# Early-fusion block: both halves of a scan block's input products before the transposes, and block 3's decays before block 2's

**Trace summary.** How to read it: one execution, slowest core, us unless ns; L and a number is a source line. 1 busy time by engine, 2 the same in 40 slices (tenths; PEclk the granted TensorE clock), 3 DMA queues, 4 the chain that set the end, 5 groups by cost and what they waited for, 6 DMA issues and landing times. The chain is left out here.

```text
span 107.4 us, 2329 instructions; the slowest of 8 cores (106.3 to 107.4 us)
## 1 busy us (share of the span) xinstructions
PE 92.8 (86%) x860; PEld 64.3 (60%) x860; DVE 78.7 (73%) x136; ACT 73.7 (69%) x184; POOL 64.9 (60%) x63
## 2 busy tenths in 40 slices
PE   5998779989899799998999878858997699999890
PEld 2357665554448557784666756636664477868580
DVE  0001269599999986989999999998999952467721
ACT  4000477779499999999997999999960012775640
POOL 8501931430299999996666999999999900400000
DMA  3989820059500000297200000000000000000002
GB/s 78 206 229 283 204 64 25 15 121 346 234 6 0 0 6 5 78 262 283 79 3 0 6 0 0 0 6 0 0 0 6 0 0 0 0 6 0 0 6 69
DMA packets 3420, 7.05 MB, mean 66 GB/s; under 512 B 1248, under 2 KB 2275, under 8 KB 3152
## 3 DMA queue, kind: packets, MB, share of 16 engines
q1 hardware_dynamic: 3296, 6.81, 22.2%
q10 hardware_dynamic: 112, 0.09, 0.3%
HBM read 6.68 MB, written 0.21 MB: 64 GB/s over the span
## 5 line engine op out<-in xcount | busy, mean ns | idle before, releaser
L683 DVE TENSOR_TENSOR_SCAN hs<-dA,ps 128x456 f32<-128x456 f32 x48 | 49.2, 1084 | 2.2 <-ACT dA L410 1.4
L357 POOL TENSOR_TENSOR hc<-hs,cbc 128x912 f32<-128x912 f32 (+1 forms) x26 | 46.3, 1823 | 3.9 <-DVE dtu L719 2.8
L410 ACT ACTIVATE dA<-dt,negA 128x226 f32<-128x226 f32 x96 | 37.2, 474 | 1.1 <-DVE dt L666 0.5
L845 PE MATMUL ps<-D,early 57*128 57x228 f32 x192 | 30.3, 393 | 3.6 <-DVE hs L683 2.3
L845 PE MATMUL ps<-c,hc 64*114 64x64 f32 (+1 forms) x360 | 21.2, 226 | 4.1 <-POOL hc L357 3.6
L845 PEld LDWEIGHTS ps<-c,hc 64*114 64x114 f32 (+1 forms) x360 | 17.1, 132 | 12.0 <-POOL hc L357 8.3
L845 PEld LDWEIGHTS ps<-D,early 57*128 57x128 f32 x192 | 14.6, 186 | 8.0 <-DVE hs L683 4.9
L845 PE MATMUL ps<-warm 128*128 128x512 bf16 (+1 forms) x42 | 12.4, 417 | 1.3 <-POOL warm L295 1.3
L343 POOL TENSOR_TENSOR D<-eye,bT 128x456 f32<-128x456 f32 x8 | 7.8, 975 | 7.8 <-DVE dtu L670 6.2
L845 PEld LDWEIGHTS ps<-warm 128*128 128x128 bf16 x42 | 4.1, 113 | 6.0 <-issue 4.2
L437 ACT ACTIVATE sq<-cenA 96x228 f32<-96x228 f32 x2 | 0.7, 386 | 9.5 <-DVE cenA L608 9.5
(11 more groups left out here) (169 smaller groups left out, 134.1 us busy)
## 6 DMA issues: line engine op xcount, KB each, us to landing
cbc<-c_rows SPq DMA_DIRECT2D x2, 1368.0 KB, 8.5
cbc<-c_rows SPq DMA_DIRECT2D x2, 456.0 KB, 5.0
early<-in_wtok SPq DMA_DIRECT2D x2, 288.0 KB, 4.6
win<-in_win SPq DMA_DIRECT2D x2, 288.0 KB, 6.5
wqk<-in_wqk SPq DMA_DIRECT2D x1, 312.0 KB
wout<-in_wout SPq DMA_DIRECT2D x1, 288.0 KB, 6.2
c<-in_c SPq DMA_DIRECT2D x1, 262.0 KB, 6.1
early<-in_pat SPq DMA_DIRECT2D x1, 216.0 KB, 3.1
```

What stands on the lines that cost most here:

```text
L357: gp.tensor_tensor(o.rearrange("p (b n t) -> p b n t", b=n, t=T), x.rearrange("p (b n t) -> p b n t", b=n, t=T), c, ALU.mult).then_inc(s[" ...
L410: ac.activation(dst[:, n, :, lo:hi], bt(dt[:, d, i, :])[:, :, lo:hi], ACT.Exp, scale=negA[:, d, i, q * STATES + n:q * STATES + n + 1]).the ...
L683: ve.tensor_tensor_scan(o, a, b_, 0.0, op0=ALU.mult, op1=ALU.add).then_inc(s["hs"], 1)
L845: return pe.matmul(o, w, x, start=start, stop=stop, **kw)
```

**Starting point.**

| what | us |
|---|---|
| time before, median of 2 runs | 109.03 (109.02 to 109.04) |
| the profiled execution's own time | 109.22 |
| its span, slowest core (of 106.3 to 107.4) | 107.4 |
| PE busy in the span | 92.8 (86%) |
| DVE (VectorE) busy | 78.7 (73%), of which the 48 scans 49.2, and 2.2 idle before them |
| ACT (ScalarE) busy | 73.7 (69%) |
| POOL (GpSimd) busy | 64.9 (60%), of which the products hc 46.3, and 3.9 idle before them |

**Reference program.**

```python
def step(h, inp):
    u_t, dt_t, B_t, C_t = inp
    dA = jnp.exp(dt_t[..., None] * A)                            # 384 channels x 16 states
    h = h * dA + dt_t[..., None] * B_t[:, None, :] * u_t[..., None]
    y = jnp.einsum('bdn,bn->bd', h, C_t)
    return (h, y)
...
x_dbl = jnp.einsum('bdl,cd->bcl', xc, x_proj_w)                  # gives dt_r, B, C
dt = jax.nn.softplus(jnp.einsum('brl,dr->bdl', dt_r, dt_w) + dt_b[None, :, None])
...
out = out_f + out_r[:, :, ::-1]
```

**Modification.**

`inputs_second` of a block moves from the beginning of the next round to the round of its `inputs_first`, behind it and ahead of the transposes `add_first` that wait for GpSimd; `add_second` of block m-3 moves from before the wait for `hs` to between the two. `x_proj` of the second direction moves ahead of round 5's `add_first`. On ScalarE the decays of block 3 come before the wait for the third transposed input (`turn` at 3), and those of block 2 after it; VectorE's wait for `dA` counts by the new order.

```diff
+DECAYS = (0, 1, 3, 2) + tuple(range(4, BLOCKS))
...
             decay(1, range(2, STATES))
+            decay(DECAYS[2])
             ac.wait_ge(s["turn"], 3)
             ac.activation(dtuT[:, 0, 2, :], bank(TURN, 128, B * 128, 256), ACT.Copy).then_inc(s["dT2"], 1)
-            for m in range(2, BLOCKS):
+            for m in DECAYS[3:]:
                 decay(m)
...
-                ve.wait_ge(s["dA"], STATES * (m + 1))
+                ve.wait_ge(s["dA"], STATES * (DECAYS.index(m) + 1))
...
             for m in range(BLOCKS):
                 if m:
-                    inputs_second(m)
-                    if m >= 3:
-                        add_second(m - 3)
...
                     pe.wait_ge(s["hs"], 2 * m)
                 if m + 1 < BLOCKS:
                     inputs_first(m + 1)
+                if m >= 3:
+                    add_second(m - 3)
+                if m + 1 < BLOCKS:
+                    inputs_second(m + 1)
+                if m == PE_AT["x_proj"]:
+                    pe.wait_ge(s["dT1"], 1)
+                    x_proj(1, TURN)
                 if m == PE_AT["dt_proj"]:
...
                 if 2 <= m < BLOCKS - 1:
                     add_first(m - 2)
-                if m == PE_AT["x_proj"]:
-                    pe.wait_ge(s["dT1"], 1)
-                    x_proj(1, TURN)
```

**Forecast.** VectorE's scans were taken to pace the loop and GpSimd its end; GpSimd's start, with the softplus 0.35 us or a little more earlier, gave 109.03 - 0.4 = 108.6 us, range 107.6 to 109.2.

**After the run.** The kernel now needs 2.1% more time.

The changed kernel takes 112.07 us (median of 11 runs), beside 109.61 us for the kernel before in the same series (10 runs). The ratio is 1.0212, 95% interval 1.016 to 1.0264: slower, where 108.6 us had been forecast; whether by more than 2% the interval leaves open. The profiled execution took 112.02 us.

What follows compares the result with a forecast made beforehand.

Steps and rivals of the forecast that it cites:

- The exponential of the softplus comes 0.3 to 0.4 us sooner: ScalarE's exponential, behind TensorE's x_proj and dt_proj, comes near 44.9 us, so VectorE's softplus step gains that, not 1.2 us.
- the rival's step: TensorE's dt_proj, behind block 7's inputs and transposes, comes later, the exponential by 0.5 us; end 109.5 us; no separate chance.
- ScalarE's idle 1.35 us takes block 3's decays, and what is behind comes about 1.2 us earlier: On ScalarE, about 1.5 us of decays fill the idle time; SiLU and block 6's decays come earlier; VectorE's 1.36 us wait goes.
- VectorE's 2.44 us of idle time is the most there is to win, and it only moves: VectorE's four loop waits, 1.36 + 0.24 + 0.37 + 0.47 us, bound the gain; about 1.5 us reappears at the softplus step.
- GpSimd carries the end, so the 0.47 us return little: GpSimd, busy from about 58 to 85.9 us, sets the end; removing VectorE's late wait helps little; gain is GpSimd's 0.35 us earlier start.

Runs made afterwards that it cites:

- the filled kernel: The changed kernel plus ten small bf16 products of zeros on TensorE before round 9's wait for the scans: ratio 0.9989 (0.9958 to 1.002), 109.36 us.
- round 9 alone changed: The kernel before with only block 9's second half inputs right behind its first and block 6's second transposes behind the wait: ratio 1.0006, 109.47 us.

**Why the prediction was wrong.**

**The main cause, shown.** 108.6 us were forecast (107.6 to 109.2) and 112.07 measured, beside 109.61 before. The change made the granted TensorE clock fall to half on some of the eight cores in every execution (3 to 8 of them), and the kernel ends with the slowest. Moving the input products ahead took work out of the thin stretch at 46 to 50 us (small products of zeros, one-column variance products, transposes), and TensorE's wait for the scans in round 9 grew from 0.31 to 0.97 us. Behind it the clock was 1.2 instead of 2.4 GHz for some 7 us on four cores of the profiled run. Such a core took 41.65 us from VectorE's softplus step near 46 us to the gating product zT behind the scans, a core at full clock 39.37: 2.28 us. With ten small products of zeros in that wait, and the changed order otherwise untouched, no core's clock fell and the kernel took 0.9989 of before (0.9958 to 1.002), where the change alone takes 1.0212. The decays' order is not the cause: TensorE's part alone took 1.029.

**How 0.7 us of idle time turned into 2 us.** At half clock the gate product took 2.69 us instead of 1.55, and in TensorE's order the transposes of dt*u for the second direction stand behind it. On the core at half clock ScalarE waited for them at this row, where on the core at full clock it did not wait:

```profile
56.25 0.38 ACT L524 ACTIVATE early<-ps 128x256 f32<-128x256 f32 x1 [2.59 <-PE ps L1104]
```

The decays queue behind that copy, and the scans waited 0.43, 0.38, 1.54 and 0.21 us for inputs and decays.

**The step that failed most** is one that was not written: the sum took TensorE's durations as given. All eight clocks stood at 1.0 before, and I had counted for each move what TensorE does earlier, but not what it then does not do while it waits. The runs show the price: a wait of 0.97 us instead of 0.31, a gate product of 2.69 us instead of 1.55, and 2.28 us on the core. The Trainium skill, "TensorE: Matmul & The Clock Gate", section "HAM oscillation — how this bites in real kernels", tells of matmul bursts that restart at the low clock after waits for data. The trace agrees in part: the slow products stand behind a wait, but on the four cores they began 0.1 to 1.6 us after it had ended. The page's example has DMA waits of 3 to 5 us; here 0.97 us was the longest in the stretch, and 0.44 us did it when only round 9 was put back, with thin work around it. By the page alone I would not have expected a fall; the measurement decides.

**"The exponential of the softplus comes 0.3 to 0.4 us sooner"**, and the end with it. Wrong in sign: this step fails even on the cores that kept their clock. x_proj, which makes dt_r, B and C for the second direction, began at 39.10, as said (39.0), beside 39.09 before (these times are of core 3 after the change and of core 4 before, whose first scans begin within 0.03 us of each other). But from its end to the transposes of B, which stand ahead of dt_proj, there were two half inputs with a set of transposes between them before (1.26 us); now the set that x_proj had passed comes first, then both halves of block 7 with another set between them (1.56 us). The prediction had not priced these one by one. dt_proj's last part, behind both halves of block 8, began at 44.49 instead of 44.08, and the exponential at 45.57 instead of 45.24: 0.33 us later. That was the rival's step ("pushed behind block 7's inputs, by 0.5 us"). With rounds 7 to 9 put back in the old order the softplus step came 0.6 us earlier than in the changed kernel, counted from the first scan, which shows what those halves cost the chain. At full clock the gating product came 0.3 us later than before, where 0.35 to 0.4 sooner was forecast.

**ScalarE's idle 1.35 us takes block 3's decays, and what is behind comes about 1.2 us earlier.** Right as far as block 6: its decays began at 38.16 instead of 39.61, and the wait of 1.36 us for them went. The copy `rows` behind them came 0.6 us sooner (0.7 said). What was missed is that ScalarE now waits for x_proj ahead of that copy; before it did not (first row before, second after, core 3):

```profile
41.12 0.34 ACT L484 ACTIVATE rows<-ps 44x228 f32<-44x228 f32 x1
```

```profile
40.49 0.36 ACT L486 ACTIVATE rows<-ps 44x228 f32<-44x228 f32 x1 [0.72 <-PE ps L847]
```

Block 7's decays queue behind the copy, and the scans waited 0.48 us for them.

**"VectorE's 2.44 us of idle time is the most there is to win, and it only moves".** The sum is right as a bound, and the idle time moved even more fully than said. The waits of 1.36, 0.24 and 0.37 us turned into 0.48 and 1.89 us (1.5 was said for the second, none for the first); 2.37 us in all on a core at full clock. The wait of 0.47 us near 73 us did go. The bound held for gains only: it said nothing of new idle time, and a core at half clock got 2.56 us of it.

**"GpSimd carries the end, so the 0.47 us return little".** Right. At full clock the scans ended 0.7 us earlier, and VectorE's last product grew from 2.35 to 3.10 us, so that the gating product started at 85.75 against 85.69. It ran alongside GpSimd's last products, which ended at 85.06 before (the 85.9 of the prediction is the end of two small operations behind them) and, counted from the first scan, 0.3 us later after the change. The Trainium skill, "SBUF — State Buffer", section "SBUF: two separate sides", says that VectorE and GpSimd share a port pair as an exclusive lock, which an operation of VectorE with two SBUF inputs needs too when GpSimd's reads SBUF; the trace fits that, with the product ending some 0.5 to 0.7 us behind GpSimd's last, but no run took GpSimd away.

**Why the first attempt to undo it failed.** With only round 9 put back the kernel took 1.0365 of before: TensorE now ran dry for 0.44 us in round 8, and on four of the six cores that fell the clock fell there. With six more products of zeros at that place the ratio was 1.0074 (1.0027 to 1.0121), and the runs of this one program that kept all clocks took 109.03 to 109.42 us, those that lost one to three 110.47 to 112.32 us. The reason for the moving gap: from the last dt_proj to the scans that round 9 waits for, ScalarE and VectorE take 5 us (44.08 to 49.04 before, 44.49 to 49.37 after). What TensorE has to do in them is what keeps it busy, and the change took a half input (0.44 us) and a set of transposes (0.24 us) out: 0.31 + 0.68 = 0.99, measured 0.97.

**Left open.** Which of the cores lose the clock differs from run to run; in the profiled run all eight had the same idle time, 0.97 to 0.98 us, and four fell; nothing in the records says why. With rounds 7 to 9 put back in the old order one of 80 core spans had a lowered clock and the gating product came as early as before, but the kernel took 1.0054 (1.0015 to 1.0093); on three of its cores the span ended 3.9 to 4.1 us after the last copies began, against 2.8 to 2.9, and no run tried why. Apart from the clock the traces show the 0.3 us that the gating product comes later; the times cannot tell it from nothing (0.9989, 0.9958 to 1.002, with the gap filled).

**What to carry to other kernels.**

When work moves ahead of a wait on TensorE, count what is left to do in the wait: idle time of the engine off the path is free only while it does not cost the clock. Look at the stretches where it is already thin (small products, transposes, waits), fill them with products of zeros in the same change, and check the granted clock of every core over several executions, not only the slowest core of one: with one gap filled a kernel here still had 13 of 80 core spans lowered. And before pulling a chain on one engine, follow it to the next engine's order: here what ScalarE won was lost where dt_proj stood behind the input products.

**What the runs showed of the hardware that was not expected.**

With a single idle stretch of 0.97 us in thin work, or of 0.44 us ahead of one-column products and 0.31 us behind them, most cores had half clock for 7 to 10 us (68 of 96 core spans in the changed kernel, 20 of 32 with round 9 put back). With idle stretches of 0.31 us (the filled kernel) and 0.34 to 0.41 us (round 9 alone changed) it came in none and one of 80. The length of the wait does not decide it alone: with 0.31 us in round 9 and the stretch in round 8 filled it still came in 13 of 80. It strikes some cores and not others: in the changed kernel 3 to 8 of 8. Eight cores make it worse than the mean: the median span of its cores at the lowered clock is 109.0 us, at the full clock 107.4, but every run has a low one, so every run pays.
